# Tying the issue of indirect gathers to TensorE's signal of two or three batches before

### What is the reference?

```python
# layer 0: mean of the neighbours
agg = segment_sum(x[src], dst) / max(counts, 1)
h0 = concat([x, agg]) @ weight
# layer 1: max of a two-layer message
msg = relu(concat([x[src], x[dst], w]) @ W1 + b1) @ W2 + b2
agg = where(deg > 0, segment_max(msg, dst), 0)
h1 = relu(concat([x, agg]) @ U1 + c1) @ U2 + c2
# layer 2: a gate on each edge, then a normalised graph convolution
ew = sigmoid(gelu(concat([x[src], x[dst]]) @ mlp_w1 + mlp_b1) @ mlp_w2 + mlp_b2)
h2 = segment_sum((x @ conv_w)[src] * dinv[src] * ew * dinv[dst], dst) + conv_b   # self loops with weight 1 too
# layer 3: attention of four heads over the incoming edges
score = sum(q[dst] * k[src]) / sqrt(32);  alpha = segment_softmax(score, dst)
out = segment_sum(v[src] * alpha, dst)
h3 = beta * x_r + (1 - beta) * out
```

### Which lines change?

`gatherer` gets two more arguments, a semaphore and a distance. Before it issues the gathers of batch n, GpSimd also waits until TensorE has signalled batch n - 2: the end of the transposes of the gathered rows (`s_turn`) in the sum and gate passes, or of the product that spreads the queries (`s_query`) in the attention pass. In the max pass it is `s_turn` of batch n - 3. The waits for the ring of eight buffers stay, and so do the buffers. `room(eng, sem, n, depth)` waits for `sem >= n - depth + 1`, and does nothing for n below depth.

```diff
-def gatherer(gp, g, table, gath, s_gath, s_go, s_free, s_copied=None):
+def gatherer(gp, g, table, gath, s_gath, s_go, s_free, s_pace, ahead, s_copied=None):
     depth = len(gath)
     for n in range(BATCHES):
         k, r = n % depth, n // depth
         if s_copied:
             stored(gp, s_copied, k, r)
         room(gp, s_free, n, depth)
+        room(gp, s_pace, n, ahead)
         gp.sem_inc(s_go, 1)
         for t in range(BT):
...
-            gatherer(gp, g, d["x"], gath, s_gath, s_go, s_turn)
+            gatherer(gp, g, d["x"], gath, s_gath, s_go, s_turn, s_turn, 2)
...
-            gatherer(gp, g, g["tab"], gath, s_gath, s_go, s_sent)
+            gatherer(gp, g, g["tab"], gath, s_gath, s_go, s_sent, s_turn, 3)
...
-            gatherer(gp, g, g["tab_h"], gath, s_gath, s_go, s_turn, s_aside)
+            gatherer(gp, g, g["tab_h"], gath, s_gath, s_go, s_turn, s_turn, 2, s_aside)
...
-            gatherer(gp, g, g["tab_kv"], gath, s_gath, s_go, s_pv)
+            gatherer(gp, g, g["tab_kv"], gath, s_gath, s_go, s_pv, s_query, 2)
```

### What does the profiler show before the change?

The page is one execution under the profiler, slowest core; times in us unless marked ns, Lnnn a source line. Parts: engine busy times, 40 slices in busy tenths (PEclk is TensorE's granted clock), DMA queues, the critical chain, the costliest instruction groups (busy, mean ns, idle before and its releaser), DMA issues. The chain is left out here.

```text
span 5546.8 us, 83023 instructions
## 1 busy us (share of the span) xinstructions
PE 3534.1 (64%) x18454; PEld 2612.5 (47%) x18454; DVE 3153.6 (57%) x6417; ACT 1364.0 (25%) x3486; POOL 3552.2 (64%) x3745
## 2 busy tenths in 40 slices
PE   4444333466666666667777777356665688888883
PEld 3333333344444444335555555245552466666662
DVE  6555222228888888514444444189884366666667
ACT  1111111222222222221111111066664122222222
POOL 7777777667777777647777777500005677777763
PEclk7555555678888888755555555589886677777775
DMA  7555555337666666326666666289994577767761
GB/s 231 185 185 181 185 185 185 124 99 206 209 207 209 205 210 208 106 76 172 170 170 171 171 170 170 68 273 304 289 288 134 172 214 216 214 213 214 215 196 50
DMA packets 834855, 1032.96 MB, mean 186 GB/s; under 512 B 234991, under 2 KB 546623, under 8 KB 834754
## 3 DMA queue, kind: packets, MB, share of 16 engines
q1 hardware_dynamic: 482964, 483.11, 28.4%
q0 software_dynamic: 145888, 323.13, 22.0%
q10 hardware_dynamic: 205902, 225.67, 11.6%
HBM read 669.10 MB, written 362.35 MB: 186 GB/s over the span
## 5 line engine op out<-in xcount | busy, mean ns | idle before, releaser
L515 POOL DMA_INDIRECT L_gath<-tab,src x832 | 797.9, 959 | 256.4 <-issue 250.8
L515 POOL DMA_INDIRECT L_gath<-in_x,src x832 | 787.7, 947 | 255.8 <-issue 249.9
L515 POOL DMA_INDIRECT L2a_gath<-tab_h,src x832 | 786.7, 946 | 256.3 <-issue 253.2
L515 POOL DMA_INDIRECT L_gath<-tab_kv,src x832 | 787.1, 946 | 253.5 <-issue 235.2
L618 DVE TENSOR_TENSOR_SCAN L_acc<-L_mask,L_acc,L_pT 128x512 f32<-128x512 bf16 x414 | 528.2, 1276 | 566.5 <-PE L_pT L576 565.2
L1407 POOL DMA_INDIRECT N_got<-run,last x196 | 191.2, 975 | 667.6 <-POOLq L116 608.9
L635 ACT ACTIVATE L_back<-L_pB 128x512 f32<-128x512 f32 x624 | 364.6, 584 | 892.4 <-PE L_pB L606 890.1
L576 PE MATMUL L_pT<-ident,L_gath 128*128 128x128 f32 x832 | 227.4, 427 | 555.7 <-DMA L_gath<-in_x,src 546.0
L606 PE MATMUL L_pB<-ident,L_acc 128*128 128x128 f32 x2496 | 530.1, 353 | 0.5 <-DVE L_acc L844 0.5
L928 DVE TENSOR_TENSOR_SCAN L2a_dest<-L2a_same,L2a_dest,L2a_pS 64x512 f32<-64x512 bf16 x207 | 263.3, 1272 | 439.4 <-PE L2a_pS L904 439.4
L606 PEld LDWEIGHTS L_pB<-ident,L_acc 128*128 128x128 f32 x2496 | 416.7, 187 | 152.7 <-issue 151.4
(11 more groups left out here) (283 smaller groups left out, 6496.2 us busy)
## 6 DMA issues: line engine op xcount, KB each, us to landing
run<-L_back ACTq DMA_DIRECT2D x416, 256.0 KB, 4.0
L_seed<-seed SPq DMA_DIRECT2D x416, 256.0 KB
run<-L_back ACTq DMA_DIRECT2D x208, 264.0 KB
L_mask<-same SPq DMA_DIRECT2D x416, 128.0 KB, 4.0
seed<-L_zeros SPq DMA_DIRECT2D x208, 256.0 KB, 4.0
sent<-L2a_gath ACTq DMA_DIRECT2D x208, 256.0 KB, 3.4
L_sent<-sent SPq DMA_DIRECT2D x208, 256.0 KB
run<-L_back SPq DMA_DIRECT2D x208, 256.0 KB, 4.7
```

The source lines that it names most:

```text
L515: gp.indirect_dma_start(out=gath[k][:, t, :], out_offset=None, in_=table, in_offset=bass.IndirectOffsetOnAxis(ap=g["src"][:, tile:tile + 1 ...
```

### How fast was the old version?

| | before |
|---|---|
| time, median of three | 5543.81 us |
| profiled execution | 5548.51 us, span 5546.8 us |
| TensorE matmul busy | 3534.1 us (64%) |
| VectorE busy | 3153.6 us (57%) |
| ScalarE busy | 1364.0 us (25%) |
| GpSimd busy | 3552.2 us (64%), 3745 instructions |
| HBM traffic | 669.10 MB read, 362.35 MB written, 186 GB/s |
| gather issues, first to last: sum pass | 5.1 to 1045.1 us |
| max pass | 1210.5 to 2260.6 us |
| gate pass | 2474.6 to 3513.5 us |
| attention pass | 4348.8 to 5388.1 us |

### What was predicted before the run?

GpSimd's gather issue, 832 a pass at 1.25 us each, was taken to bound the gather passes. 5543.8 us plus 29.5 us at the first pass's start plus 3 us for the rest gave 5576 us, range 5567 to 5592 us.

### Faster or slower?

Run time went up by 1.3%.

The kernel takes 5616.45 us (median of six runs, 5610.61 to 5631.36) against 5544.53 us before (six runs beside it, 5541.46 to 5550.65): a ratio of 1.0131, 95% interval 1.0117 to 1.0145. The forecast was 5576 us, with a range to 5592 us: the direction was right, the size was less than half of what was measured.

The account below looks back on a forecast made before the run.

Parts of the forecast that it names:

- Any wait added to GpSimd goes to the end of its pass: All four gather passes: GpSimd sets the time at 1.25 us a gather, so any added wait lengthens its pass.
- The start of the sum pass: First pass: batch 2 waits for TensorE's first signal, going out at about 45.2 instead of 15.7 us, losing 29.5 us.
- The other three passes: Max, gate and attention passes: signal some microseconds early, except about 1 us lost at the attention pass's first batches.
- The steady state: Gathers after the start: the new wait is nearly free, stalling a tenth or two of a us in some batches.
- 2 to 4 us on all that: Total for steady-state stalls, the rest of the first pass and the other three, including about 1 us in attention.
- How many batches: Steady state: only some of the batches stall, by a tenth or two of a us.
- some microseconds early: Elsewhere in the first pass and in the other three: TensorE's signal precedes GpSimd's need, except at attention's first batches.

### Why was the prediction right in direction and wrong in size?

The change costs 72 us (5616.45 against 5544.53 us, ratio 1.0131) because GpSimd has no slack in the passes that gather: it issues 832 gathers at 1.25 us each, and all that it waits is added to the pass. The loss lies in the first pass, the sum pass. About 28.6 us are lost once, at its start; about 35 us are lost in short stalls, 0.8 us in a typical case, 33 us of them at every second batch of its second half. Five gaps inside batches, whose cause isn't shown, add 7 us. With the first part taken away alone (the wait begins with batch 32) the kernel took 5575.78 us, 38 us over the kernel before, which took 5537.81 us beside these runs. With the second part taken away nearly alone (TensorE signals before its transposes and not after them) it took 5568.54 us, 31 us over it.

- **"Any wait added to GpSimd goes to the end of its pass": right.** The last gather of the sum pass moved by 68 us, from 1045.1 to 1113.2 us, and the runs that removed a part of the stalls moved it back by that part (1082.2 and 1079.3 us).
- **The start of the sum pass, forecast at 29.5 us: right.** Before the change batch 2 was issued at 15.70 us; now it has to wait for TensorE's first transposes of gathered rows, and it went out at 44.70 us after a gap of 28.92 us, of which 0.30 us is the usual one. TensorE's setup came forward by only 0.7 us with fewer gathers beside it (its transposes of batch 0 began at 43.25 us, against 43.95 us; in the other runs they began between 43.7 and 44.3 us).
- **The other three passes, forecast at a few microseconds or less: right.** With the wait in those three alone the ratio was 0.9996 (0.9986 to 1.0006).
- **The steady state, "2 to 4 us on all that": wrong, and this is the step that failed.** The short stalls took 35 us, and the gaps inside batches 7 us more. The prediction compared the end of TensorE's transposes, 701.61 us, with the start of the gathers that would have to wait for them, 701.85 us, and read that as just in time. But a signal isn't an issue: in the changed kernel a stalled batch starts after the end of the transposes that release it by 0.80 us, the same at nearly all stalls. With it, the same rows give 701.61 + 0.80 = 702.41 us, a stall of 0.56 us instead of none. The missing 0.80 us decides it: worked out over all batches of the second half from the trace of the kernel before, an estimate, the stalls are 1 us without it and 17 us with it.
- **How many batches: also mis-sized, as "some", with the signal "some microseconds early" elsewhere in the pass.** The trace before shows it if the landings are listed: from batch 106 on every second batch (48 of 50 pairs) lands 3.3 to 4.9 us after its last issue, and its neighbours after 1.7 us. GpSimd needs 5.29 us from there to the wait for that batch (0.30 us, four gathers of the next batch, 0.30 us). Landing, transposes and those 0.80 us take 3.7 + 1.12 + 0.80 = 5.6 us with a late landing and 3.6 us with an early one. In the first half a late landing takes 2.7 us, which makes 4.6 us: there the signal is early, but by 0.7 us and not by some microseconds.
- **Why landings are late: the bursts of other transfers.** Of each pair of batches the run stores (256 KB a batch), zero fills (256 KB) and mask loads (128 KB) go out together, and the batch whose gathers are in flight then lands late. With all zero fills moved into the first half, the stalls moved there with them: about 36 us in the first half and under 2 us in the second, for 1.7 and about 33 us. Why the unmoved fills make landings late only in the second half stays open. The traces show that TensorE takes up the two batches of a pair 3.9 us apart in the first half and 3.0 us apart in the second (kernel before), so their bursts lie closer together there; whether that is cause or consequence isn't shown.

The 17 us worked out from the landings of the kernel before are half of the 33 us measured, because the late landings themselves became later: 3.93 us instead of 3.70 us on average over batches 110 to 207, and 4.0 to 4.8 us in 32 of 50 pairs. Whether that is the shifted meeting of gathers and bursts stays open; it isn't the stall as such, for with the signal before the transposes the late landings took 4.32 us and hardly a batch stalled.

The Trainium skill, in "Perfetto Trace Analysis", section "DMA Instruction — SWDGE (GPSIMD)", says that the profile's end of such an instruction is the writing of its last descriptor, and that the data may still be moving. This case's traces agree: TensorE takes up a batch 1.5 to 4.9 us after the end of its last gather instruction in the steady state of the kernels before and after. The Trainium skill, in "DMA: Bandwidth & Descriptors", section "Queues, rings and completion order", says that each DMA engine takes turns between the queues that it has work for, a packet at a time. The measurements fit that, since gathers in their own queue still land 2 us later beside a burst of the others; they don't show the packets' order.

### What carries over to other kernels?

A wait that makes a producer keep step with its consumer costs the producer nothing only if its distance covers the latest landing, the consumer's work and the time from its signal to the producer's next start, added up; list the landings over the whole pass, since two neighbours here differed by 2 us and the first half said nothing of the second. Where the producer is the bottleneck, a signal sent before the consumer's work instead of after it can be enough (35 us of short stalls became 2 us here), and the start needs its own look: a wait tied to an engine with a long setup hands the whole setup to the producer. Such a wait should serve something; here no run got measurably faster by having fewer gathers in flight.

### What was new about the hardware?

From the end of TensorE's transposes, as the profile models it, to the start of the gather that GpSimd had to hold back for them the traces show 0.80 us, where the gap between two gathers is 0.30 us; no row splits it further. And even issues don't make even landings: with gathers issued every 1.25 us, the DMA engines of the kernel before went between 0.26 and 0.92 busy in windows of 2 us, and landings alternated between 1.7 and 3.7 us for about 100 batches. GpSimd's gaps aren't always waits that the program asks for, either: five times in the changed kernel, 88 gathers apart, 1.70 us passed before a gather with no wait in front of it.
